# GpSimd clears the stacked scores' operand first, the padded value operands behind its last weight piece; ten filler matmuls instead of thirteen

## The chip, the cores and the metric

The kernel runs on the 8 NeuronCores of one Trainium2 chip, each with its own TensorE (PE, matrix products), VectorE (DVE), ScalarE (ACT), GpSimd (POOL) and SyncE (SP, which issues most DMAs). A core pair works on one of four sequences; every core computes 128 of its 256 rows of output. The metric is the device time of one execution in microseconds, which is that of the slowest core. Times in this text are us from the first instruction of a core unless marked otherwise.

## What is computed

Two transformer layers, each attention and a linear layer with a residual and a layer norm behind each of the four steps. Cut to what matters:

```python
x = _layernorm(x + _L0_attn_ref(x, Wq, bq, Wk, bk, Wv, bv, Wo, bo))   # 32 heads of 16, 8 key/value heads, causal
x = _layernorm(x + _L0_ffn_ref(x, q_scales, q_vals, bias))            # 512x512, dequantized weights
x = _layernorm(x + _L1_attn_ref(x, w_qkv, w_o))                       # 32 heads of 128, 8 key/value heads, sqrt-ALiBi
x = _layernorm(x + _L1_ffn_ref(x, kernel))                            # 512x512, int8 codes
```

x is 4 x 256 x 512 in float32.

## The kernel before

Every product is made of three fp32r matmuls: each operand is split into a high part (rounded to fp32r, by ScalarE or VectorE) and a low part (what is left, by VectorE or GpSimd), and high x high, high x low and low x high are added in PSUM. The order of each engine's instructions is written out by hand, in one block per engine; semaphores tie the engines together. Where `hold` stands, the engine waits on its own instruction.

The change lies in the first 30 us, layer 0's projection and first scores:

- SP and ACT issue the loads: x transposed in two halves (`xt`), the weights of k, q0 to q3 and v in six pieces (`W0raw`, three for each half of x), constants (`first`), tables.
- DVE clears the operand of the fillers (`OTh`, L890) and a 32-partition part of `stacked` (L891), casts the first half of x to its high part (`XTh`, L893), makes its low part (L871) and the low parts of six of the eight weight pieces (L879, L881).
- ACT splits the weights' high parts (L719) and the second half of x (L744), and only then, in the same queue, takes the finished banks of k and q0 to q3 (`q_or_k`, L724). Between these it makes k's masked copies (L728, L736).
- POOL clears `Vzh` and `Vzl` (L647, L648), writes `minus_half` (L649) and clears its half of `stacked` (L650); then it makes the low parts of weight pieces 2 and 7 (`W0_POOL`, L654) and `terms_lo` (L658), and goes on to the normalisation of the first unit of scores (L375).
- PE multiplies `WARM` filler matmuls on the zeroed `OTh` (`warm_up`, L1143). Then `project0` makes for each half of x and each of the six weight tiles one group of six matmuls (L1128 high x high, L1132 high x low, L1136 low x high). After that come the first scores (`scores0`): units 0 and 1 from terms in place (L1109 to L1111), the others from `stacked`, in which SP stacks the terms by DMA (L615); those matmuls are at L1172.

`stacked` is the operand in which the three products of a score are stacked along the partitions; rows that no DMA fills have to be zero. `Vzh` and `Vzl` are the high and low parts of layer 0's values, padded with zeros so that each head group fills its own columns of the output; ACT copies the values into `Vzh` (L765) and DVE makes `Vzl` (L929) once v is transposed. `consts_set` counts the memsets of `Vzh`, `Vzl` and `minus_half`.

Of the kernel before, what the change touches and what calls it, by code (L numbers as in the profile page):

```python
# [18 lines left out]
F32 = mybir.dt.float32  # L19
# [57 lines left out]
def a_use(what):  # L77
    return A_USES.index(what)
# [7 lines left out]
LOADED = CHUNKS[2:]  # L86
SLOTS = 4
SPLIT_SLOT = [c if c < 4 else c % 2 if c < 8 else (c + 2) % 4 for c in range(len(CHUNKS))]
WARM = 13
WARM_RAMP = 2  # L90
X_PARTS = 2
HC = KC // X_PARTS
# [27 lines left out]
def hold(eng, semaphore, count):  # L120

    eng.wait_ge(semaphore, count)
    eng.nop(nofuse=True)


def two_layers(nc, x_in, xt_in, first_in, w0_in, tables_in, qv_in, qs_in, wo0_in, bias_in, chunks_in, codes_in, out):
    root = ExitStack()
    with root:
        def sb(name, shape, dt=F32, scope=root):
            return scope.enter_context(nc.sbuf_tensor(name, shape, dt))  # L130

        def sem(name):
            return root.enter_context(nc.semaphore(name))
# [40 lines left out]
        Vzh = sb("Vzh", [P, TILES, NKV * STEP], F32R, early3)  # L174
        Vzl = sb("Vzl", [P, TILES, NKV * STEP], F32R, early3)
# [95 lines left out]
        consts_set, zeros_set = sem("consts_set"), sem("zeros_set")  # L271
# [100 lines left out]
        def unit_norm(pool, n, heads=range(GRP)):  # L372
            hold(pool, rec_ready, n + 1)
            view, scale = norm_views(n, heads)
            nc.gpsimd.tensor_tensor(view, view, scale, ALU.mult).then_inc(norm_done, 1)  # L375
# [7 lines left out]
        def norm_views(n, heads):  # L383
            i, w, h = n % SBUFS, width(n), slice(heads.start, heads.stop)
            return (scores_sb[:, i, h, 0:w],
                    rowrec[:, i, h].unsqueeze(2).broadcast_to([P, len(heads), w]))
# [63 lines left out]
        def norm_rstd(pool, i):  # L450
            hold(pool, var_ready, i + 1 if i < LN["attn1"] else i + 2)
            nc.gpsimd.tensor_tensor(rstd[:], vareps[:], minus_half[:], ALU.pow).then_inc(rstd_ready, 1)  # L452
# [19 lines left out]
        def add_bias(pool, j, which):  # L472

            if which == 1:
                hold(pool, normed, LN["attn0", j] + 1)
            elif j == 0:
                pool.wait_ge(x_loaded, 16)
                hold(pool, bias_loaded, 16)
            t = ORDER[j]
            nc.gpsimd.tensor_tensor(XB[:, t, :], X[:, t, :], bias_b[:, which, :], ALU.add).then_inc(biased, 1)  # L480
# [29 lines left out]
        def vk_take_hi(act, u):  # L510
            hi, _, bank = vk_to(u)
            act.wait_ge(vk_full, u + 1)
            nc.scalar.activation(hi, bank, ACT.Copy).then_inc(vk_hi, 1)
# [28 lines left out]
        def split_lo_pool(pool, c):  # L542
            s = SPLIT_SLOT[c]
            for j in range(KC - pool_pieces(c), KC):
                hold(pool, w_hi, KC * (c - SPLIT1) + j + 1)
                nc.gpsimd.tensor_tensor(Wl[s][:, j, :], raw[(c - 2) % SLOTS][:, j, :], Wh[s][:, j, :].bitcast(F32),  # L546
                                        ALU.subtract).then_inc(w_lo_pool, 1)
# [9 lines left out]
        def wo0_split_lo(pool, k):  # L557
            hold(pool, wo0_hi, k + 1)
            nc.gpsimd.tensor_tensor(Wl[0][:, k, :], wo0[:, k, :], Wh[0][:, k, :].bitcast(F32),
                                    ALU.subtract).then_inc(wo0_lo, 1)  # L560
# [6 lines left out]
        def wf_split_lo(pool, i):  # L567
            hold(pool, wf_hi, i + 1)
            nc.gpsimd.tensor_tensor(Wl[1][:, i, :], qv[:, i, :].bitcast(F32), Wh[1][:, i, :].bitcast(F32),
                                    ALU.subtract).then_inc(wf_lo, 1)  # L570
# [7 lines left out]
        def beside(g):  # L578

            order = [None] + CHUNKS[CHUNKS.index("Q3"):]  # L580
            return (order[2 * g:2 * g + 2] + [None, None])[:2]

        def w0_piece(i):
            part, tiles = W0_PIECES[i]
            return part, slice(tiles[0], tiles[-1] + 1)
# [58 lines left out]

        @block.gpsimd
        def _(pool):
            nc.gpsimd.memset(Vzh[:].bitcast(F32), 0.0).then_inc(consts_set, 1)  # L647
            nc.gpsimd.memset(Vzl[:].bitcast(F32), 0.0).then_inc(consts_set, 1)  # L648
            nc.gpsimd.memset(minus_half[:], -0.5).then_inc(consts_set, 1)  # L649
            nc.gpsimd.memset(stacked[:, PAIRS // 2:].bitcast(F32), 0.0).then_inc(stack_zeroed, 1)  # L650
            for i in W0_POOL:
                hold(pool, w0_hi, i + 1)
                part, tiles = w0_piece(i)
                nc.gpsimd.tensor_tensor(W0l[:, part, tiles], W0raw[:, part, tiles], W0h[:, part, tiles].bitcast(F32),  # L654
                                        ALU.subtract).then_inc(w0_lo_pool, 1)
            pool.wait_ge(first_loaded, 16)
            hold(pool, a_read, a_use("k") + 1)
            nc.gpsimd.tensor_tensor(terms_lo[:, KS], k_lo.bitcast(F32).unsqueeze(1).broadcast_to([P, 2, S]),  # L658
                                    parity.unsqueeze(2).broadcast_to([P, 2, S]), ALU.mult).then_inc(k_lo_masked, 1)
            unit_norm(pool, 0)  # L660
            wo0_split_lo(pool, 0)
            for n in range(FIRST1):
                if n == T_APPLY:
                    hold(pool, consts_set, 3)
                    norm_rstd(pool, LN["attn0", 0])
                if n + 1 < FIRST1 and n + 1 not in NORM_DVE:
                    unit_norm(pool, n + 1)
                if n in WO0_SLOTS:
                    wo0_split_lo(pool, WO0_SLOTS[n])
                if n in WF_HI_AT:  # L670
                    wf_split_lo(pool, WF_HI_AT[n])
                if n == 5:
                    add_bias(pool, 0, 0)
            add_bias(pool, 0, 1)

            def chunk_lo(name):
                if name:
                    split_lo_pool(pool, CHUNKS.index(name))

            add_bias(pool, 1, 0)  # L680
            chunk_lo("V0")
            norm_rstd(pool, LN["ffn0", 0])
            chunk_lo("V1")
            norm_rstd(pool, LN["attn0", 1])
            add_bias(pool, 1, 1)
            chunk_lo("Q0")
            norm_rstd(pool, LN["ffn0", 1])
            chunk_lo("Q1")
            chunk_lo("K0")
            chunk_lo("K1")  # L690
            chunk_lo("Q2")
            unit_norm(pool, FIRST1)
            for g in range(NKV):
                first_chunk, second_chunk = beside(g)
                if g + 1 < NKV:
                    unit_norm(pool, FIRST1 + g + 1, range(GRP) if g + 2 < NKV else range(GRP // 2))
                if g == 0:
                    chunk_lo("O0")
                chunk_lo(first_chunk)
                chunk_lo(second_chunk)  # L700
                if g == NKV - 2:
                    nc.gpsimd.memset(minus_fours[:].bitcast(F32), -4.0).then_inc(codes_ready, 1)
                    hold(pool, codes_loaded, 32)
                    nc.gpsimd.tensor_copy(codes_f[:], codes_i[:].bitcast(I8)).then_inc(codes_ready, 1)

            norm_rstd(pool, LN["ffn1"])

        @block.scalar
        def _(act):
            def a_wait(what):  # L710
                act.wait_ge(a_full, a_use(what) + 1)
                return banks[A_BANK[a_use(what)]]
# [48 lines left out]
            unit_exp(act, 0, 0)  # L761
            unit_exp(act, 0, 1)
            bank = a_wait("vt")
            act.wait_ge(consts_set, 2)
            nc.scalar.activation(Vzh[:].rearrange("p t (g c) -> p t g c", c=STEP)[:, :, :, 0:HD0],  # L765
                                 bank[:, 0:S].rearrange("p (t g d) -> p t g d", t=TILES, d=HD0),
                                 ACT.Copy).then_inc(a_hi, 1)
# [338 lines left out]
        def _(pe):  # L1106
# [34 lines left out]
            def warm_up(count):  # L1141
                for _ in range(count):
                    nc.tensor.matmul(banks[7][:], OTh[:, 0, 0, :], OTh[:, 0], start=True, stop=True)  # L1143

            pe.wait_ge(zeros_set, 1)
            warm_up(WARM)
            for part in range(X_PARTS):
# [351 lines left out]
```

## Time and profile before

| | us |
|---|---|
| median of 3 runs (lowest, highest) | 200.85 (199.65, 204.76) |
| the profiled execution | 199.8 |
| its span on the slowest core, core 1 | 198.0 |
| spans of all cores | 195.0 to 198.0 |
| busy on core 1: PE, DVE, ACT, POOL | 176.4, 162.1, 139.3, 106.8 |

The profile records one execution on all cores. A row of the order of instructions gives the start, the duration, the engine, the line of the kernel, the operation, what is written and read and its size, and in brackets how long the engine had been idle before it and what released it. The granted clock is the share of full speed that TensorE was given; TensorE has two levels, 1.2 and 2.4 GHz, so 0.5 is the lower. Instructions of PE overlap in the records, so the spacing of starts says more than the durations.

### The profile page before, as it was taken

To read this page: it belongs to the slowest core of one execution; us is meant where nothing else is said; L and a number is where in the kernel's file an instruction comes from. 1 tells how busy PE (TensorE), PEld (TensorE's weight loads), DVE (VectorE), ACT (ScalarE), POOL (GpSimd) and SP (SyncE) were. 2 spreads that over 40 slices of the span, in tenths; PEclk is the share of its full clock that TensorE was granted. 3 is DMA by queue.
4 is the path that set the end of the run, shared out by engine and by line. 5 is a ranking of instruction groups with operands and counts; after the bars stand their busy time and mean duration, and the time that the engine had idled before them with its cause. 6 is when DMAs were issued, how large, how long until landed. Compare 5 with 4: busy or idle time off the path is not lost. (4 is left out here: it accounts for less than half of the span.)

```text
span 198.0 us, 3276 instructions; the slowest of 8 cores (195.0 to 198.0 us)
## 1 busy us (share of the span) xinstructions
PE 176.4 (89%) x990; PEld 147.4 (74%) x990; DVE 162.1 (82%) x410; ACT 139.3 (70%) x374; POOL 106.8 (54%) x78
## 2 busy tenths in 40 slices
PE   7599857999999596999998999999999999989960
PEld 5399746888878384787897997888888878866840
DVE  6952679998899978859869678999998999887473
ACT  3434999999999682443883667998897889874200
POOL 8732076999458861564253127367768575835001
PEclk9959999999999999999999999999999999999995
DMA  5980479999960003366653810565765756000001
GB/s 159 292 267 2 94 168 257 228 308 321 334 262 2 5 0 86 126 225 215 212 204 103 285 50 0 212 214 169 258 225 199 233 194 212 0 7 0 0 0 55
DMA packets 6722, 30.58 MB, mean 154 GB/s; under 512 B 944, under 2 KB 1968, under 8 KB 3760
## 3 DMA queue, kind: packets, MB, share of 16 engines
q1 hardware_dynamic: 6272, 29.90, 47.2%
q10 hardware_dynamic: 432, 0.46, 0.7%
q8 instruction: 8, 0.13, 0.3%
q14 instruction: 10, 0.08, 0.1%
HBM read 27.74 MB, written 0.26 MB: 141 GB/s over the span
## 5 line engine op out<-in xcount | busy, mean ns | idle before, releaser
L375 POOL TENSOR_TENSOR scores_sb<-scores_sb,rowrec 128x1024 f32<-128x1024 f32 (+1 forms) x22 | 37.5, 1702 | 43.2 <-DVE rowrec L365 34.2
L358 ACT ACTIVATE scores_sb<-scores_sb,rowmin 128x256 f32<-128x256 f32 (+1 forms) x96 | 44.8, 476 | 6.3 <-DVE rowmin L348 6.1
L539 DVE TENSOR_TENSOR Wl<-raw,Wh 128x512 fp32r<-128x512 f32 x54 | 48.1, 919 | 0.0
L532 ACT ACTIVATE Wh<-raw 128x512 fp32r<-128x512 f32 x80 | 44.8, 627 | 1.8 <-PE bank L1207 1.7
L546 POOL TENSOR_TENSOR Wl<-raw,Wh 128x512 fp32r<-128x512 f32 x26 | 38.8, 1508 | 13.3 <-ACT Wh L532 13.3
L348 DVE CUSTOM_DVE_ANT_0 scores_sb<-bank,tables 128x256 f32<-128x256 f32 (+1 forms) x96 | 31.7, 373 | 2.9 <-issue 1.2
L420 DVE TENSOR_TENSOR PTl<-bank,PTh 128x512 fp32r<-128x512 f32 x40 | 26.6, 681 | 1.7 <-ACT PTh L416 1.4
L408 PE MATMUL bank<-first,scores_sb 128*128 128x128 f32 x160 | 23.1, 275 | 3.5 <-POOL scores_sb L375 2.1
L416 ACT ACTIVATE PTh<-bank 128x512 fp32r<-128x512 f32 x40 | 23.2, 598 | 3.5 <-PE bank L408 3.5
L408 PEld LDWEIGHTS bank<-first,scores_sb 128*128 128x128 f32 x160 | 18.3, 141 | 8.3 <-POOL scores_sb L375 3.3
L358 ACT ACTIVATION_READ_ACCUMULATOR scores_sb<-scores_sb,rowmin 128x1 f32 x96 | 19.4, 202 | 0.0
L452 POOL TENSOR_TENSOR rstd<-vareps,minus_half 128x1 f32<-128x1 f32 x5 | 3.7, 738 | 19.6 <-DVE vareps L1099 13.3
L1109 PE MATMUL bank<-Wh,XTh 128*128 128x512 f32 x32 | 12.9, 402 | 0.0
L1111 PE MATMUL bank<-Wh,XTl 128*128 128x512 f32 x32 | 12.6, 394 | 0.0
L1110 PE MATMUL bank<-Wl,XTh 128*128 128x512 f32 x32 | 12.6, 394 | 0.0
L432 ACT ACTIVATE OTh<-bank 128x512 fp32r<-128x512 f32 x10 | 6.0, 596 | 9.0 <-PE bank L1353 8.2
L1207 PE MATMUL bank<-Wh,OTh 128*128 128x512 f32 x40 | 11.6, 411 | 0.1
L1172 PE MATMUL bank<-stacked 128*128 128x256 f32 x56 | 10.1, 302 | 1.3 <-DMA stacked<-terms_hi 1.3
L437 DVE TENSOR_TENSOR OTl<-bank,OTh 128x512 fp32r<-128x512 f32 x10 | 6.9, 687 | 5.3 <-ACT OTh L432 5.2
L1207 PE MATMUL bank<-Wl,OTh 128*128 128x512 f32 x40 | 11.1, 395 | 0.0
L1207 PE MATMUL bank<-Wh,OTl 128*128 128x512 f32 x40 | 11.0, 396 | 0.0
L1109 PE MATMUL bank<-KTh,QTh 128*128 128x256 f32 x32 | 9.5, 298 | 1.5 <-DVE KTl L518 0.8
(147 smaller groups left out, 427.9 us busy)
## 6 DMA issues: line engine op xcount, KB each, us to landing
raw<-chunks_in SPq DMA_DIRECT2D x20, 1024.0 KB, 5.7
W0raw<-w_in SPq DMA_DIRECT2D x5, 256.0 KB, 7.1
wo<-wo_in SPq DMA_DIRECT2D x1, 1024.0 KB, 11.0
qv<-q_vals_in SPq DMA_DIRECT2D x1, 1024.0 KB, 7.7
qs<-q_scales_in SPq DMA_DIRECT2D x1, 1024.0 KB, 9.9
stacked<-terms_hi SPq DMA_DIRECT2D x4, 192.0 KB, 3.7
scores_sb<-xt_in SPq DMA_DIRECT2D x2, 256.0 KB, 5.3
stacked<-terms_hi SPq DMA_DIRECT2D x4, 128.0 KB, 3.7
```

The lines of the kernel that those rows point to most:

```text
L348: last = nc.vector.tensor_tensor_reduce(out=scores_sb[:, i, h, 0:w], in0=score_bank(n, half)[:, (h % 2) * S:(h % 2) * S + w], in1=table, s ...
L358: last = nc.scalar.activation(row, row, ACT.Exp, bias=rowmin[:, i, h:h + 1], scale=-1.0, accum_out=rowsum[:, i, h:h + 1])
L375: nc.gpsimd.tensor_tensor(view, view, scale, ALU.mult).then_inc(norm_done, 1)
L408: last = nc.tensor.transpose(turned_bank(p)[:, h * P:(h + 1) * P], scores_sb[:, n % SBUFS, h, part * P:(part + 1) * P], ident)
L416: nc.scalar.activation(PTh[:, p % PARTS, :], turned_bank(p)[:], ACT.Copy).then_inc(pt_hi, 1)
L420: nc.vector.tensor_tensor(PTl[:, p % PARTS, :], turned_bank(p)[:], PTh[:, p % PARTS, :].bitcast(F32), ALU.subtract).then_inc(pt_lo, 1)
L532: nc.scalar.activation(Wh[s][:, j, :], raw[(c - 2) % SLOTS][:, j, :], ACT.Copy).then_inc(w_hi, 1)
L539: nc.vector.tensor_tensor(Wl[s][:, j, :], raw[(c - 2) % SLOTS][:, j, :], Wh[s][:, j, :].bitcast(F32), ALU.subtract).then_inc(w_lo_dve, 1)
L546: nc.gpsimd.tensor_tensor(Wl[s][:, j, :], raw[(c - 2) % SLOTS][:, j, :], Wh[s][:, j, :].bitcast(F32), ALU.subtract).then_inc(w_lo_pool, 1)
L1109: nc.tensor.matmul(out_ap, lh, rh, start=start, stop=False)
L1110: nc.tensor.matmul(out_ap, lh, rl, start=False, stop=False)
L1207: done = nc.tensor.matmul(out_ap, (xh, xh, xl)[kind][:, c, :], (wh, wl, wh)[kind][:, c, :], start=(first and i == 0), stop=(last and i == ...
```

## The change

POOL's first two memsets, of `Vzh` and `Vzl`, move behind `terms_lo`; `minus_half` and the memset of `stacked` are then the first that it does. ACT's copy into `Vzh` waits for a count of 3 instead of 2 on `consts_set`, as `minus_half` is now counted before the two others. `WARM` goes from 13 to 10.

```diff
-WARM = 13
+WARM = 10
@@ block.gpsimd
-            nc.gpsimd.memset(Vzh[:].bitcast(F32), 0.0).then_inc(consts_set, 1)
-            nc.gpsimd.memset(Vzl[:].bitcast(F32), 0.0).then_inc(consts_set, 1)
             nc.gpsimd.memset(minus_half[:], -0.5).then_inc(consts_set, 1)
             nc.gpsimd.memset(stacked[:, PAIRS // 2:].bitcast(F32), 0.0).then_inc(stack_zeroed, 1)
             for i in W0_POOL:
...
             nc.gpsimd.tensor_tensor(terms_lo[:, KS], k_lo.bitcast(F32).unsqueeze(1).broadcast_to([P, 2, S]),
                                     parity.unsqueeze(2).broadcast_to([P, 2, S]), ALU.mult).then_inc(k_lo_masked, 1)
+            nc.gpsimd.memset(Vzh[:].bitcast(F32), 0.0).then_inc(consts_set, 1)
+            nc.gpsimd.memset(Vzl[:].bitcast(F32), 0.0).then_inc(consts_set, 1)
             unit_norm(pool, 0)
@@ block.scalar
             bank = a_wait("vt")
-            act.wait_ge(consts_set, 2)
+            act.wait_ge(consts_set, 3)
```

## Rows read from the trace of the kernel before

**Rows 1.** List of cores: span and mean granted clock of TensorE

```profile
core 0: 195.8 us, clock 0.973
core 1: 198.0 us, clock 0.971
core 2: 195.0 us, clock 0.994
core 3: 196.6 us, clock 0.986
...
core 5: 197.0 us, clock 0.971
core 6: 196.9 us, clock 0.971
```

**Rows 2.** Order of instructions, core 1, start: start us, us, engine, line, operation

```profile
0.74 2.02 POOL L647 MEMSET Vzh<- 128x2304 f32 x1 [0.29 <-POOLq L1479]
...
1.45 5.16 PE L1143 MATMUL bank<-OTh 128*128 128x512 f32 x13 [1.45 <-DVE OTh L890]
...
2.10 2.62 DVE L891 MEMSET stacked<- 32x3072 f32 x1 [0.70 <-issue]
...
4.68 2.66 POOL L650 MEMSET stacked<- 128x3072 f32 x1
4.75 2.88 DVE L893 CAST XTh<-scores_sb 128x512 fp32r<-128x512 f32 x1
...
7.67 0.51 PE L1128 MATMUL bank<-XTh,W0h 128*128 128x256 f32 x2 [1.06 <-DVE XTh L893]
```

**Rows 3.** Order of instructions, core 3, its fillers, cast and first projection matmuls

```profile
1.46 5.69 PE L1143 MATMUL bank<-OTh 128*128 128x512 f32 x13 [1.46 <-DVE OTh L890]
...
7.92 0.43 DVE L893 CAST XTh<-scores_sb 128x512 fp32r<-128x512 f32 x1 [3.21 <-DMA scores_sb<-xt_in]
...
8.80 0.47 PE L1128 MATMUL bank<-XTh,W0h 128*128 128x256 f32 x2 [1.66 <-ACT W0h L719]
```

**Rows 4.** Order of instructions, ACT's take of k on cores 1, 2, 3, 5

```profile
17.36 0.47 ACT L724 ACTIVATE XB<-bank,bk_s 128x256 fp32r<-128x256 f32 x1 [5.54 <-PE bank L1136]
...
14.33 0.47 ACT L724 ACTIVATE XB<-bank,bk_s 128x256 fp32r<-128x256 f32 x1 [0.55 <-PE bank L1136]
...
15.89 0.47 ACT L724 ACTIVATE XB<-bank,bk_s 128x256 fp32r<-128x256 f32 x1 [2.01 <-PE bank L1136]
...
14.56 0.47 ACT L724 ACTIVATE XB<-bank,bk_s 128x256 fp32r<-128x256 f32 x1 [1.04 <-PE bank L1136]
```

**Rows 5.** Order of instructions, first stacked score matmuls on core 1, then core 2

```profile
26.08 0.74 PE L1172 MATMUL bank<-stacked 128*128 128x256 f32 x4 [1.33 <-DMA stacked<-terms_hi]
...
23.12 0.74 PE L1172 MATMUL bank<-stacked 128*128 128x256 f32 x4 [1.40 <-DMA stacked<-terms_hi]
```

**Rows 6.** Stretches of core 1: busy PE, PEld, DVE, ACT, POOL; granted clock; DMA share; GB/s

```profile
10.00:12.50 2.50, 2.50 (x12) 2.50 (x13) 2.50 (x7) 1.62 (x4) 0.54 (x1) 0.50 1.05 347
```

**Rows 7.** Order of instructions, PE of core 1: starts of successive groups

```profile
12.96 0.63 PE L1128 MATMUL bank<-XTh,W0h 128*128 128x256 f32 x2
...
14.24 0.63 PE L1128 MATMUL bank<-XTh,W0h 128*128 128x256 f32 x2
...
18.52 0.40 PE L1128 MATMUL bank<-XTh,W0h 128*128 128x256 f32 x2
...
19.23 0.40 PE L1128 MATMUL bank<-XTh,W0h 128*128 128x256 f32 x2
```

**Rows 8.** Core 0: GpSimd's terms_lo, a q take beside it, and line L765

```profile
15.54 1.04 POOL L658 TENSOR_TENSOR terms_lo<-XB,first 128x512 fp32r<-128x512 f32 x1
...
15.68 0.48 DVE L887 SCALAR_TENSOR_TENSOR terms_lo<-bank,first,terms_hi 128x256 fp32r<-128x256 f32 x1 [0.16 <-ACT terms_hi L724]
...
L765 ACT ACTIVATE Vzh<-bank x1: 376/376/376, 21.8 to 21.8; 128x256 fp32r<-128x256 f32 x1
```

**Rows 9.** Order of instructions, core 1, GpSimd's first weight piece

```profile
8.14 1.34 POOL L654 TENSOR_TENSOR W0l<-W0raw,W0h 128x512 fp32r<-128x512 f32 x1 [0.80 <-ACT W0h L719]
```

## Prediction

> **What bounds the kernel now.** I read the list of cores first. The time is that of the slowest core: 198.0 us on core 1, with cores 5, 6, 3 and 0 at 197.0, 196.9, 196.6 and 195.8 and core 2 at 195.0 [rows 1]. The profiled execution took 199.8 us, so 1.8 us lie around the longest span. A change can only pay as far as it shortens the core that is last afterwards, so each core is looked at by itself.
>
> The order of instructions at the start of core 1 shows the place of the change. GpSimd clears Vzh and Vzl (two memsets of 2.02 us, only the first is shown) and then its half of the stacked operand, which runs from 4.68 to 7.34. VectorE's cast of the first half of x starts at 4.75 and takes 2.88 us, until 7.63 [rows 2]. On core 3 the same cast starts at 7.92, when GpSimd's memsets are over, and takes 0.43 [rows 3]. So the cast was not slow by itself: it stood until the memset's end and then needed about 0.29 more. TensorE's fillers end at 6.61, and its first projection matmul starts at 7.67, right behind the cast [rows 2].
>
> How far can that start move the rest? The row to read is ScalarE's first take of the k bank, because ScalarE does all its weight splits ahead of it, in order. The idle time in front of that row is what an earlier projection can win, no more. It is 5.54 us on core 1, 0.55 on core 2, 2.01 on core 3 and 1.04 on core 5, each ended by TensorE [rows 4]. The rest of it is the landing of the weights.
>
> That a gain there lasts to the end is seen by comparing two cores. The first stacked score matmul starts at 26.08 on core 1 and at 23.12 on core 2, 2.96 us apart [rows 5]; their spans are 3.0 us apart [rows 1]. Over 170 us nothing catches up, so I carry a gain at the start one to one.
>
> Core 1 is late for a second reason: from 10.0 to 12.5 its granted clock is 0.50, TensorE's lower level of 1.2 GHz [rows 6]. One group of six matmuls (a tile of one half of x) then takes 1.28 us (12.96 to 14.24) against 0.71 at 2.4 GHz (18.52 to 19.23) [rows 7].
>
> **The change part by part.**
>
> *Stacked memset first, the Vz memsets out of the start.* Of GpSimd's 6.7 us before its first weight piece 4.04 go. The stacked memset then runs from about 0.8 to 3.5 (0.74 plus 2.66 and a short constant), so nothing of GpSimd's is left at 4.75. The cast takes 0.43 there instead of 2.88 and ends at 5.18: 2.45 us earlier on a core whose x is there by then, as on core 1. On core 3 x lands at 7.92, so the gain is nothing [rows 2, 3]. That VectorE's own memset ends at 4.72 and would hold the cast before that is not touched. The semaphore that the stacked DMAs wait for is set earlier, but they also wait for terms_lo, which ends at 16.58 on core 0 [rows 8]: nothing.
>
> The Trainium skill (SBUF — State Buffer, "Who interferes with whom") says that a VectorE cast in a two-port mode and a GpSimd instruction exclude each other for the whole instruction; the trace agrees (2.88 against 0.43 us). By the same section an instruction of VectorE with at most one SBUF input, outside those modes, isn't held by GpSimd; by that the new place of the memsets, next part, costs nothing, and the sum would be the same.
>
> *The Vz memsets behind terms_lo.* On core 0 GpSimd's terms_lo starts at 15.54 and takes 1.04; two memsets of 2.02 bring it to 20.62. ScalarE needs Vzh at 21.8 [rows 2, 8], so 1.2 us are left, and both ends move together if the projection moves. Queued behind them on GpSimd is the first normalisation, which needs the exponentials that come after that; behind the Vzh copy on ScalarE are the exponentials of the second unit. If the cover were gone, up to 4.04 - 1.2 = 2.8 us would fall on both. The wait for a count of 3 instead of 2 adds only the small constant, which is done before them. I take nothing. Could the memsets hold VectorE, which then takes the q banks? Beside GpSimd's terms_lo such a take (15.68, PSUM in) lasts 0.48 [rows 8], so that is the nearest row and I take 0; the other end is a wait for one whole memset as the cast showed, 2.02. No memset of GpSimd beside such a take is in the trace of before.
>
> *Ten fillers instead of thirteen.* They took 5.16 us on core 1 and 5.69 on core 3 [rows 2, 3]; ten of thirteen are 3.97 and 4.38, so they end near 5.42 and 5.84. On core 1 that is just behind the new cast (5.18), and no idle time arises: the projection starts near 5.4 instead of 7.67. On core 3 the first projection matmul stays at 8.80, and the idle time before it grows from 1.66 to 2.96. What the longer gap does to the clock is the unknown. Bounds for core 3: nothing, or its first two groups at the lower level, 2 x (1.28 - 0.71) = 1.14 us. No row is nearer to one end, and I take the middle, 0.6.
>
> *Core by core.* On core 1 the third tile's low part still waits for GpSimd's piece, which starts at 8.14 and takes 1.34, until 9.48 [rows 9]. From there the third group has 0.24 left and four more lead to k's last (0.71 each): 12.6 at 2.4 GHz; at 1.2 GHz throughout 9.48 + 0.43 + 4 x 1.28 = 15.0. ScalarE is free at 17.36 - 5.54 = 11.82 [rows 4], so it takes k at 12.6 to 15.0 instead of 17.36: 2.4 to 4.8 us, a span of 193.2 to 195.6. Core 5 gets at most its 1.04: 196.0. Core 2 gets at most 0.55. Core 3, late of x, gets nothing and may lose 0.6: 197.2. So the last core changes from core 1 to a core like core 3, and of core 1's 2.4 to 4.8 us only 198.0 - 197.2 = 0.8 are kept. 197.2 + 1.8 = 199.0 us against the 199.8 of the profiled execution. Two of the three runs shown are 0.15 below and 1.05 above that execution, so I add 0.3 for a typical run: **199.3 us**, 0.8% below the median of 200.85.
>
> **Rivals.**
>
> *The late core loses nothing.* Then core 3 ends at 196.6 or sooner (up to 2.01 us are open in front of its k take) and core 5 or core 0 is last at 195.8 to 196.0: 197.6 to 198.1 with the 1.8, with the 0.3 about 198. For it: core 3's mean clock of 0.986, above core 1's 0.971 [rows 1], though its gap was the longer one. Against: the gap nearly doubles.
>
> *Hidden anyway.* Where the weights and x land late, ScalarE is the one that is last: 0.55 on core 2. If in most executions a core with late x is the slowest, and the clock there doesn't change, the time stays at 199.8 to 200.8. For it: core 3 is already within 1.4 us of core 1.
>
> *The clock, other side: slower.* Fewer fillers and a longer gap let a late core work at 1.2 GHz through the projection. From 8.80 seven groups of 1.28 lead to k's last, 17.8 instead of 15.89, +1.9; the four q groups then come every 1.28 instead of 0.71, +2.3: span 200.8, 202.6 us. If the clock comes back at 15.5, between 14.24 and 18.52 as on core 1 [rows 7], five groups are done by then and two take 1.4: 16.9, +1.0, 199.4. It decides once the low stretch on a core that starts at 8.80 lasts beyond about 16; I price it at 201.5. For it: core 1 fell to 0.50 soon after stops such as the 1.06 us at 7.67 [rows 2, 6]. Against: with steady work behind it the clock came back within the projection [rows 7]. The Trainium skill (TensorE: Matmul & The Clock Gate, Part 1) says that "the default state is throttled, and activity releases the throttle", which speaks for this rival; the trace agrees as far as core 1 idled before its clock fell.
>
> *The memsets hold VectorE or ScalarE.* One memset ahead of the last q take: +2.02, about 201.3. Against: the 0.48 of [rows 8] and the 1.2 us of slack.
>
> **How the numbers follow.** Forecast (198.6 to 199.8) 0.42; the late core loses nothing (197.0 to 198.6) 0.24; hidden anyway (199.8 to 201) 0.17; clock 0.11; memsets in the way 0.06. Range 197.3 to 201.5: below it lies a part of the second case, above it most of the two last, together under 0.2. About 2%, 4 us, is what a measurement of this kernel can tell from no change. Below 196.8 would need every late core to gain at once: 0.04. Above 204.9 needs the clock at its worst and a late memset together: 0.03. Within: 0.93.
>
> **What would show it.** In the changed kernel the cast on a core with early x takes about 0.43 us from 4.75, and the first projection matmul starts near 5.4; on a core with late x it starts where it did, with a gap before it longer by about 1.3 us. Vzh's copy on ScalarE is ended by its bank or by ScalarE's own queue, not by GpSimd. The q takes stay at 0.48. The slowest core is one with late x. The prediction is wrong if a core with early x is still the last through its start, if GpSimd's memsets end the wait of the Vzh copy, or if late cores show a granted clock near 0.5 through most of the projection.

## The result, and the profile after

The changed kernel is faster by 0.8%: the ratio of its times to those of the kernel before is 0.992, interval 0.990 to 0.995. Its median is 199.15 us over 12 runs, the profiled execution took 198.29 us with a longest span of 196.5. (The ratio leaves out disturbed executions, in which a whole die runs at a lower clock; the medians hold them, so that the kernel before reads 202.13 us in this comparison, and without them the changed kernel reads 198.43.)

The list of cores after, against [rows 1]:

```profile
core 0: 193.0 us, clock 0.994
core 1: 194.5 us, clock 0.989
core 2: 193.5 us, clock 0.989
core 3: 193.1 us, clock 0.994
core 4: 196.5 us, clock 0.988
core 5: 193.7 us, clock 0.995
core 6: 194.3 us, clock 0.979
core 7: 196.1 us, clock 0.979
```

The middle of the eight spans falls from 196.5 (between 196.4 and 196.6) to 194.0, by 2.5 us, but the longest only by 1.5. That is one execution of each: on average over the runs behind the ratio of the repeat (below), the middle falls from 196.3 to 194.2 and the longest from 198.3 to 196.2, about 2 us both. So the gain is a gain of most cores and of the kernel, and what this profile asks is what holds cores 4 and 7 back.

The order of instructions on core 0, a core with early x: first the start, which answers to [rows 2]; then ScalarE's take of k, which answers to [rows 4]; then GpSimd's terms_lo and the moved memsets with the q takes beside them and the copy into Vzh, which answer to [rows 8].

```profile
0.73 0.10 POOL L647 MEMSET minus_half<- 128x1 f32 x1 [0.29 <-POOLq L1479]
0.77 2.66 POOL L648 MEMSET stacked<- 128x3072 f32 x1
...
1.46 4.64 PE L1143 MATMUL bank<-OTh 128*128 128x512 f32 x10 [1.46 <-DVE OTh L890]
...
4.75 0.43 DVE L893 CAST XTh<-scores_sb 128x512 fp32r<-128x512 f32 x1
...
5.95 0.71 PE L1128 MATMUL bank<-XTh,W0h 128*128 128x256 f32 x2
...
12.68 0.46 ACT L724 ACTIVATE XB<-bank,bk_s 128x256 fp32r<-128x256 f32 x1
...
14.17 1.04 POOL L656 TENSOR_TENSOR terms_lo<-XB,first 128x512 fp32r<-128x512 f32 x1
15.15 2.02 POOL L658 MEMSET Vzh<- 128x2304 f32 x1
15.82 0.48 DVE L887 SCALAR_TENSOR_TENSOR terms_lo<-bank,first,terms_hi 128x256 fp32r<-128x256 f32 x1 [0.28 <-ACT terms_hi L724]
...
17.11 2.02 POOL L659 MEMSET Vzl<- 128x2304 f32 x1
...
20.40 0.38 ACT L765 ACTIVATE Vzh<-bank 128x256 fp32r<-128x256 f32 x1
```

The cast takes 0.43 us at the same start at which it took 2.88. The projection starts at 5.95, behind the fillers, without an idle time. ScalarE takes k with no bracket behind the row: it came straight from its weight splits, so TensorE no longer sets this. It is so on seven of the eight cores; before, all but one had waited for TensorE there. The q take beside the Vzh memset still lasts 0.48, and the copy into Vzh at 20.40 comes 1.27 us after the memsets' end at 19.13 (on the eight cores, 1.25 to 1.9 us).

The same rows on core 4, the slowest, where x lands at 6.92, and its granted clock in two later stretches (columns: the stretch, its length, PE busy with the count of instructions, granted clock, DMA share, GB/s):

```profile
6.92 0.43 DVE L893 CAST XTh<-scores_sb 128x512 fp32r<-128x512 f32 x1 [2.20 <-DMA scores_sb<-xt_in]
...
7.67 0.76 PE L1128 MATMUL bank<-XTh,W0h 128*128 128x256 f32 x2 [1.58 <-ACT W0h L719]
...
9.15 0.63 PE L1128 MATMUL bank<-XTh,W0h 128*128 128x256 f32 x2
10.43 0.54 PE L1128 MATMUL bank<-XTh,W0h 128*128 128x256 f32 x2
...
14.44 0.48 ACT L724 ACTIVATE XB<-bank,bk_s 128x256 fp32r<-128x256 f32 x1 [1.64 <-PE bank L1136]
```

```profile
65.00:67.50 2.50, 1.88 (x7) 0.57 0.03 7
67.50:70.00 2.50, 2.50 (x10) 0.75 0.00 0
```

Core 4 is late twice. Its fillers end at 6.09, TensorE stands for 1.58 us, and of the first groups two come 1.28 us apart (9.15 to 10.43), the spacing of the lower level [rows 7]. ScalarE then waits 1.64 for k. And from 65 us on its clock falls to 0.57. Cores 6 and 7 show that same later fall. What it costs is seen from the first stacked score matmul on, here core 0, then core 4:

```profile
21.06 0.74 PE L1172 MATMUL bank<-stacked 128*128 128x256 f32 x4 [1.35 <-DMA stacked<-terms_hi]
...
23.18 0.75 PE L1172 MATMUL bank<-stacked 128*128 128x256 f32 x4 [1.35 <-DMA stacked<-terms_hi]
```

From there to the end of the span 171.9 us are left on core 0 and 173.3 on core 4; on core 7, from 22.32, 173.8. So the later fall costs about 1.5 us.

### The profile page after: what moved, and what is told of

Read it like the earlier page. It is cut to its first block and busy times, and to the rows that moved or that the text cites. A ratio compares the mean times of both kernels' runs of the same rounds, so it can differ in the third digit from the quotient of the medians.

```text
span 196.5 us, 3270 instructions; the slowest of 8 cores (193.0 to 196.5 us)
## 1 busy us (share of the span) xinstructions
PE 175.5 (89%) x987; PEld 146.5 (75%) x987; DVE 159.3 (81%) x410; ACT 139.4 (71%) x374; POOL 106.6 (54%) x78
## 5 line engine op out<-in xcount | busy, mean ns | idle before, releaser
L546 POOL TENSOR_TENSOR Wl<-raw,Wh 128x512 fp32r<-128x512 f32 x26 | 38.9, 1510 | 13.7 <-ACT Wh L532 13.7
L408 PE MATMUL bank<-first,scores_sb 128*128 128x128 f32 x160 | 23.6, 279 | 3.5 <-POOL scores_sb L375 2.1
L452 POOL TENSOR_TENSOR rstd<-vareps,minus_half 128x1 f32<-128x1 f32 x5 | 3.7, 740 | 20.6 <-DVE vareps L1099 13.3
```

Of the source, the lines that this page charges most:

```text
L408: last = nc.tensor.transpose(turned_bank(p)[:, h * P:(h + 1) * P], scores_sb[:, n % SBUFS, h, part * P:(part + 1) * P], ident)
```

## Experiments

Eleven kernels. Ratios are to the kernel before, run on the same chip.

**The whole change again, and its two parts.** The first is the change as it is; the second has only the memsets moved, the third only the fillers cut:

```diff
 # memsets only: the change with
-WARM = 10
+WARM = 13
 # fillers only: the kernel before with
-WARM = 13
+WARM = 10
```

> The change as it is, beside its parts on the same chip. Both theories: a ratio of 0.990 to 0.995 to the kernel before, since that was measured. In the profile the slowest core is one whose first half of x lands after about 5.8 us, or one whose clock fell later on; on cores with x there by 4.75 us the cast takes 0.43 us.

> The memsets moved as in the change, but thirteen fillers kept. Theory A (the memsets bring the gain, the fillers only make room and change little, because ScalarE's take of k is bound by the landing of the weights): a ratio of 0.990 to 0.996, k taken on most cores with no idle time before it, first projection matmul near 7.0 us, behind the fillers. Theory B (the fillers must go as well, as thirteen of them last until 6.6 to 7.4 us and hold the projection): a ratio of 0.997 to 1.000, with idle time of 0.5 us or more in front of the k take on most cores.

> Ten fillers, the memsets where they were before. Theory A: the projection still starts at 7.67 us or later, behind the cast, so nothing is gained; the longer gap of some 1.7 us or more before it lets more cores work at the lower clock through the projection: a ratio of 1.000 to 1.010. Theory B: the fillers alone bring part of the gain: below 0.997.

Measured: 0.990 (0.983 to 0.996) for both, 0.991 (0.988 to 0.995) for the memsets alone, 0.999 (0.997 to 1.001) for the fillers alone. So the memsets bring the gain and the fillers bring nothing that can be measured: theory A. With thirteen fillers and the memsets moved, core 0 goes:

```profile
1.46 5.91 PE L1143 MATMUL bank<-OTh 128*128 128x512 f32 x13 [1.46 <-DVE OTh L890]
...
4.75 0.43 DVE L893 CAST XTh<-scores_sb 128x512 fp32r<-128x512 f32 x1
...
7.17 0.47 PE L1128 MATMUL bank<-XTh,W0h 128*128 128x256 f32 x2
...
12.86 0.48 ACT L724 ACTIVATE XB<-bank,bk_s 128x256 fp32r<-128x256 f32 x1 [0.21 <-PE bank L1136]
```

The projection starts 1.22 us later than with ten fillers (7.17 against 5.95), and k is taken 0.18 later. What the three fillers cost at the start is hidden by the wait for the weights.

With the fillers cut alone, the same core goes:

```profile
4.75 2.87 DVE L893 CAST XTh<-scores_sb 128x512 fp32r<-128x512 f32 x1
...
7.67 0.50 PE L1128 MATMUL bank<-XTh,W0h 128*128 128x256 f32 x2 [1.89 <-DVE XTh L893]
...
17.21 0.47 ACT L724 ACTIVATE XB<-bank,bk_s 128x256 fp32r<-128x256 f32 x1 [3.77 <-PE bank L1136]
```

```profile
7.50:10.00 2.50, 1.27 (x5) 0.74 1.04 261
10.00:12.50 2.50, 2.50 (x12) 0.50 1.03 321
12.50:15.00 2.50, 2.50 (x14) 0.50 0.91 321
```

The cast still stands until 7.62, the gap before the projection grows to 1.89, and the clock is at its lower level from about 9 to 15. In the kernel before this happened on cores 1 and 3; here six of eight cores are at a granted clock of 0.50 to 0.67 in one stretch or more between 7.5 and 12.5, and on all eight at least one group starts 1.28 us behind the one before, the spacing of the lower level. The time does not show it, since it goes by the slowest core and one such core was there before: on average over the runs behind the ratio the middle core ends 1.0 us later than in the kernel before (197.3 against 196.3), the longest at the same time (198.2 against 198.3).

**Four fillers.** The change with `WARM = 4`.

> The change with four fillers instead of ten; they end near 3.2 us. Theory A (TensorE has to be kept at work to have its full clock in the projection, and a low clock there costs): the projection runs at 1.28 us a group for a good part on most cores, idle time of 0.5 to 3 us before the k take, a ratio to the kernel before of 1.000 to 1.012, so slower than the change by 0.8 to 2%. Theory B (the landing of the weights hides the clock): ratio 0.990 to 0.995, as with ten.

Measured: 0.995 (0.992 to 0.998), at the upper end of theory B's range: still faster than before, and less so than with ten (0.990), though the two intervals overlap. The profile is that of theory A: groups 1.28 us apart on all eight cores, and idle time of 0.5 to 1.8 us before the k take on six. On core 2 the groups of the projection come 1.28 us apart, and k is taken at 14.65 behind a wait of 1.64:

```profile
7.00 0.77 PE L1128 MATMUL bank<-XTh,W0h 128*128 128x256 f32 x2 [3.46 <-ACT W0h L719]
8.49 0.63 PE L1128 MATMUL bank<-XTh,W0h 128*128 128x256 f32 x2
9.77 0.63 PE L1128 MATMUL bank<-XTh,W0h 128*128 128x256 f32 x2
11.05 0.63 PE L1128 MATMUL bank<-XTh,W0h 128*128 128x256 f32 x2
12.26 0.40 PE L1128 MATMUL bank<-XTh,W0h 128*128 128x256 f32 x2
```

So the lower level does cost here (on average the middle core ends at 195.6 us, with ten at 194.2), and the landing of the weights hides part of it: on the cores with early x, 0, 4 and 7, k is taken at 13.0 to 13.7, against 12.7 to 13.3 on cores 0, 3 and 5 with ten.

**Late x on every core.** The first half of x is issued behind two weight pieces, once in the kernel before and once in the changed one:

```diff
-            load_x(0)
             load_w0(sp, 1)
             load_w0(sp, 2)
+            load_x(0)
             load_x(1)
```

> The kernel before, with the first half of x issued behind two weight pieces, so that it lands late on all cores; beside the same edit on the changed kernel. Casts start at 7 us or later on all cores, most of them behind GpSimd's memsets and so at about 0.43 us. Both theories: slower than before, ratio 1.000 to 1.010. Its difference to the next run is what counts.

> The same late x on the changed kernel. Theory A (a core with late x gains nothing from the moved memsets and loses a little by the longer gap behind ten fillers): the same time as the kernel before with late x or up to 0.6 us more, ratio to the kernel before 1.000 to 1.013. Theory B (the moved memsets help a late core as well, by freeing GpSimd and VectorE for the low parts of the weights): at least 0.8 us faster than the kernel before with late x.

Measured: 1.009 (1.005 to 1.012) and 1.008 (1.005 to 1.011); medians 202.65 and 202.5 us. With x late everywhere the change is worth nothing that the intervals show, and it costs nothing either: theory A. The cast on core 0, the kernel before first:

```profile
9.24 0.43 DVE L893 CAST XTh<-scores_sb 128x512 fp32r<-128x512 f32 x1 [4.52 <-DMA scores_sb<-xt_in]
```

```profile
9.47 0.43 DVE L893 CAST XTh<-scores_sb 128x512 fp32r<-128x512 f32 x1 [4.76 <-DMA scores_sb<-xt_in]
```

On most cores of the kernel before the memsets are over when x comes, and the cast takes 0.43 in both.

**Two ways to get the operands sooner.** In the first, SP waits for the last weight piece before it issues the tables and Wo0. In the second, the first half of x comes by two DMAs from two queues.

```diff
 # tables later
+            sp.wait_ge(w0_loaded[5], 16)
             sp.dma_start(tables[:], tables_in).then_inc(tables_loaded, 16)
 # x from two queues
-            load_x(0)
+            sp.dma_start(xt[:, 0:1], xt_in[:, 0:1]).then_inc(xt_loaded[0], 16)
...
+            act.dma_start(xt[:, 1:2], xt_in[:, 1:2]).then_inc(xt_loaded[0], 16)
             load_w0(act, 0)
...
-            v.wait_ge(xt_loaded[0], 16)
+            v.wait_ge(xt_loaded[0], 32)
```

> The change, and SP waits for the last weight piece before it issues the loads of the tables and of Wo0 (1.3 MB behind them). With the change, ScalarE takes k with no idle time before it on seven of eight cores, at 12.4 to 14.2 us, so the landing of the weight pieces should set the start. Theory A (the later loads share the DMA engines with the weight pieces and hold them up): k is taken up to 1 us earlier, a ratio to the kernel before of 0.984 to 0.990. Theory B (the pieces are ahead in the queue anyway, their own 2 MB set the landing): k taken at the same times, ratio 0.990 to 0.995; the tables then land later, and if they land behind the first unit of scores, it is slower.

> The change, and the first half of x is loaded by two DMAs of 128 KB, one from SP and one from ACT ahead of its weight piece. Theory A (a late first half of x makes a core late; from two queues it lands sooner): the latest cast of a core starts near 5.5 us instead of 6.4 to 7.9, ratio to the kernel before 0.985 to 0.991. Theory B (when x lands is set by what all cores load together, not by the queue): casts start as before, from 4.75 to about 7, ratio 0.990 to 0.995.

Measured: 1.002 (0.998 to 1.005) and 0.997 (0.994 to 1.000). Both lose most of the gain, and neither lies in a range that its theories gave; the interval of the second still overlaps that of the change. With the tables later, k is taken at 12.1 to 15.5 us, against 12.4 to 14.4 with the change; on core 3 TensorE then waits 2.8 us for the first stacked operand, where it waits 1.38 on that core of the changed kernel. SP's first stacking DMAs there take 2.37 us to issue instead of 1.24. That they stand behind Wo0, which now leaves at 11.91, is likely and was not tested alone.

With x from two queues, the cast starts by 5.57 us on all cores, as theory A said, but the first weight piece, behind x on ACT's queue, lands later in its place. Core 6:

```profile
5.57 0.43 DVE L894 CAST XTh<-scores_sb 128x512 fp32r<-128x512 f32 x1 [0.85 <-DMA scores_sb<-xt_in]
7.82 1.99 ACT L719 ACTIVATE W0h<-W0raw 128x256 fp32r<-128x256 f32 x4 [4.38 <-DMA W0raw<-w_in]
...
8.38 0.77 PE L1129 MATMUL bank<-XTh,W0h 128*128 128x256 f32 x2 [2.29 <-ACT W0h L719]
```

The first matmul needs both, so an earlier x bought with a later weight piece wins nothing.

**Work in a later gap.** The change with four fillers behind the transposes of the first layer norm's output, into a bank that is free then; then the same with thirteen fillers at the start; then with four more between the scores of units 1 and 2.

```diff
                 if n == T_X1:
                     turn_x(X1_TURN[0], LN["attn0", 0])
+                    pe.wait_ge(scores_read, 2 * (FIRST1 - 1))
+                    warm_up(4, 1)
```

> The change, and four more fillers behind the transposes of the first layer norm's output, near 64 us, where TensorE waits some 1.2 us for unit 15. Theory A (after the change the slowest core is one whose granted clock falls to about 0.5 between 65 and 70 us, which costs it 1.5 us; work in the gap keeps the clock): the granted clock stays at 0.95 or more from 65 to 70 on all cores, no core's span is more than 172.5 us behind its first stacked score matmul, ratio to the kernel before 0.984 to 0.990. Theory B (the fall there isn't due to that gap, or the four fillers hold unit 15): the clock still falls on some cores, ratio 0.990 to 0.997.

> The memsets moved, thirteen fillers kept, and the four later fillers near 64 us. Theory A (cutting the fillers to ten brought nothing, and on cores with late x it costs the clock, as on two cores in the profile with the later fillers, where the granted clock was 0.55 to 0.57 from 10 to 12.5 us): no core's clock falls before 15 us, ratio to the kernel before 0.981 to 0.987, not above that with ten (0.987). Theory B (ten are worth something on cores with early x): 0.988 to 0.992.

> The kernel with thirteen and four later fillers, and four more between the scores of units 1 and 2, where TensorE waits 1.35 us for the first stacked operand. Theory A (the fall of the clock between 22 and 30 us, which is on one to five cores of each profile, comes from that gap): granted clock 0.95 or more from 22.5 to 35 us on all cores, ratio 0.979 to 0.986. Theory B (that fall is cheap, since other engines set the pace there): the clock stays but the time is the same within 0.3% as without.

Measured: 0.987 (0.981 to 0.993), 0.984 (0.981 to 0.987), 0.985 (0.981 to 0.989). The second, at a median of 197.61 us, is faster than the kernel before by 1.6%, and its interval lies clear of that of the change in its longer comparison (0.990 to 0.995), though the two were not run side by side. The granted clock from 65 to 67.5 us on core 4, in the changed kernel (shown above) and with the later fillers:

```profile
65.00:67.50 2.50, 2.50 (x13) 1.00 0.00 0
```

With the later fillers no core of the three profiles, 24 in all, falls between 65 and 70 us. In the other ten profiles, those of before and after among them, 27 of 80 cores fall there. So work in that gap keeps the clock: theory A of the first. The gap alone does not decide which core falls, as TensorE waits 1.21 us there on core 0 of the changed kernel too, which keeps 1.00; what does is not shown.

Thirteen fillers against ten is not settled: the two ratios differ by less than their intervals. What the profiles add is that with ten two cores with late x still fell in the projection (core 2, x at 6.89: 0.57 from 10 to 12.5, k at 14.86), and with thirteen, in the profiles of the memsets-only kernel and of the second here, none did.

Theory A of the first also said that no core would need more than 172.5 us from its first stacked score matmul. That missed, on the slowest core: core 2, at 197.0 us, needs 173.4 where the others need 171.6 to 172.3. It shows a third fall of the clock:

```profile
27.50:30.00 2.50, 1.87 (x10) 0.50 0.74 274
30.00:32.50 2.50, 2.50 (x10) 0.50 1.10 202
```

So does core 1 of the second run, at 196.1 us its slowest: 0.50 from 25 to 30, 0.79 from 30 to 32.5, and 174.2 us against 172.2 to 172.7 on the others. Core 0 of the kernel before had it as well (0.50 from 25 to 30, 0.69 behind that, 173.4). Where the fall is nearly over by 30 us, as on cores 1, 4 and 5 of the first run, nothing of it is left in the time (172.0 to 172.3).

Four fillers more between the scores change no time, as theory B said. But its reason, that a fall there is cheap, does not hold where the fall lasts beyond 30 us. Whether those fillers keep it off stays open: in the profile of that run cores 0, 1, 6 and 7 show a granted clock of 0.81 from 22.5 to 30, and the other four read 1.00 from there to 35, but where a profile has a fall that lasts beyond 30 us, only one or two of its eight cores show it.

## Why the prediction was right, and the steps that missed

**The cast.** Right: 2.88 to 0.43 us where x is early, nothing where it is late. The memsets-only run shows the first, the pair with late x the second. The kernel before had a finer sign: on cores 0, 4 and 7 the cast starts at 6.96, 6.12 and 5.83 and takes 0.66, 1.50 and 1.79, so that it ends at 7.62 on all three, 0.28 behind the memset's 7.34. Core 4 of the kernel before:

```profile
6.12 1.50 DVE L893 CAST XTh<-scores_sb 128x512 fp32r<-128x512 f32 x1 [1.41 <-DMA scores_sb<-xt_in]
```

That one waits for the whole instruction of the other is what the Trainium skill's rule on the shared port says (SBUF — State Buffer, "Who interferes with whom").

**The moved memsets cost nothing.** Right, and now there is a row for it, where before there was only terms_lo: 0.48 us for a q take beside a memset, and at least 1.25 us left ahead of the Vzh copy, against the 1.2 estimated.

**The bound by ScalarE.** Right in kind. The idle time before the k take is gone on seven cores, and what is left is the landing of the weights. Core 2, for which I gave at most 0.55 us, took k 1.21 earlier, since the weights themselves landed sooner in that execution (ScalarE's last split ended at 13.22, before at 13.77); the bound holds for the landings of one execution only.

**The fillers' end.** Mis-sized. I scaled thirteen to ten by share and got 5.42 us for core 1 and 5.84 for core 3; on six of eight cores ten end at 6.0 to 6.1. Ten last 4.6 us because the last of the thirteen ran at full clock on core 1 and the first ten do not: where all thirteen are slow, as on core 0 of the kernel before, they last 5.92, 0.43 for each one more. A core with early x so starts at 5.9 instead of 5.4; hidden behind the weights, it cost nothing.

**The late core.** The forecast was a span of 197.2 for a core with late x, and a time of 199.3 us; they are 196.5 and 199.15. The slowest core is one with late x, which idles 1.58 us before its projection and starts that at the lower level: of the kind that the step had. The term was mis-sized all the same. Its base, core 3 of the kernel before, was at the lower level in part of its projection already, with a third and a fourth group of 1.33 and 1.28 us:

```profile
10.00:12.50 2.50, 2.50 (x14) 0.53 1.03 340
```

So the 0.6 came on top of a price that was partly in the 196.6. And 0.6, from 0 to 1.14, was too small by itself: the first groups of core 4 are 1.48, 1.28 and 0.86 us apart instead of 0.71, 1.5 us in all. Of that some 0.4 is not the clock, as the first two groups are 1.08 to 1.16 apart on cores 1, 2 and 6 as well, which work at the upper level; the other 1.1 lies at the upper bound. Nor is the gap shown to be the cause: core 5 of the same execution has no gap and its first groups are 1.28 apart too, and core 0 of the run with later fillers has a gap of 1.60 and starts at the upper level.

That x landed at 6.92 in this execution and not at 7.92 made up for the price, which is luck, and so is how near 199.15 is to 199.3: the 198.43 us of the section on the result lie nearer to the 198 of the rival in which the late core loses nothing.

And the step missed half of why that core is last: the fall at 65 us. I had carried each core's span whole, with the later falls that cores 0, 5, 6 and 7 of the kernel before had in it, and never asked what made up 1.5 us of difference in rests that should be equal. Without that fall core 4 would have ended near 195.1 (23.18 + 171.9), and core 7, which is not late in the projection, would not be second. In the repeat, where no core has the fall at 65 us, the longest span is 194.5.

**The rivals.** The late core loses nothing: not so, as core 4 shows, though the time came near. Hidden anyway: so on a core with late x, as the pair shows, but not for the kernel. The clock: it is real (with the fillers alone cut, all eight cores have groups at the lower level), yet with the memsets moved ten fillers are followed by real work on most cores, and what is left is paid by a core like core 4. It did not turn the sign even with four. The memsets in the way: didn't happen.

## What to carry to other kernels

An operation that is long in one place and short in another on the same engine, with the same shape, may be waiting for something it shares; look for what ends when it ends, on the neighbouring engine, and move that behind the start. On a kernel whose time is that of the slowest of eight cores, list what makes each core late before pricing a gain: here the core that was last afterwards was late by its start and by a fall of the clock 60 us behind it. Then keep TensorE at work in its gaps where an idle stretch is followed by long steady work; four matmuls of 512 columns in one wait removed a fall of the clock that cost a core 1.5 us.

## Not expected

The granted clock's record begins at 1.00, and the first stretches read 1.00 where the spacing of the groups, 1.28 us, shows the lower level: on core 4 of the changed kernel the stretch from 7.5 to 10 us reads so (first line), and with four fillers all of the projection does (second line, core 2).

```profile
7.50:10.00 2.50, 2.33 (x10) 1.00 1.00 357
```

```profile
7.50:10.00 2.50, 2.50 (x14) 1.00 1.01 361
```

So for the start the spacing is the measure, not the clock's column.

In the run with thirteen and four later fillers, a granted clock of 0.81 shows on three cores of one die from 22.5 to 30 us (the fourth, core 1, has it up to 22.5 and then falls to 0.50), on core 0 for instance:

```profile
25.00:27.50 2.50, 1.22 (x10) 0.81 0.98 281
```

That is neither of the two levels. The Trainium skill (TensorE: Matmul & The Clock Gate, Part 1) names a peak-current limit that takes a whole die to 13/16, which is 0.81; the value agrees, and which load brought it on here was not tried.
